# A macaron block on one core: a first feed-forward with skipped down products, and scales of h made on ScalarE

## The chip, the cores and the metric

The kernel runs on one core of a Trainium2 chip. The core has five engines that run their own instruction streams side by side: TensorE (PE, matrix products), VectorE (DVE), ScalarE (ACT), GpSimd (POOL) and SyncE (SP, which here issues the DMAs). They meet only at semaphores. The metric is the time of one execution on the device, in microseconds (us); the median of three runs counts.

## The reference

The input x is 4 x 2048 rows of 256 numbers. Three steps follow each other:

```
x = x + 0.5 * ffn(layernorm(x))        # first feed-forward
x = x + attention(layernorm(x))        # causal, one head of 256
x = x + 0.5 * ffn(layernorm(x))        # second feed-forward, same weights

ffn(z):       h = silu(q(z) @ q(w_gate).T) * (q(z) @ q(w_up).T)      # 704 columns
              return q(h) @ q(w_down).T                              # 256 columns
q(v):         per block of 16: scale = max(max|v| / 6, 1e-12)
              round |v| / scale to {0, .5, 1, 1.5, 2, 3, 4, 6}, times sign and scale
```

So each operand of a feed-forward product is quantised to a four-bit grid with a scale for every 16 numbers, and h, which is made in the kernel, must be quantised there as well.

## The kernel before, in words

The 8192 rows are 64 tiles of 128 rows, worked on as 32 pairs. Each feed-forward is a loop over the pairs. A tile n of it passes through these steps, each by an instruction of its own:

- TensorE multiplies the quantised, transposed x with the gate and up weights: 18 matmuls (L2023).
- ScalarE applies silu (L852). VectorE multiplies it with the up product to h (L1217), takes the maximum of every 16 (L1221), makes the scales (L1226) and their reciprocal (L1230).
- GpSimd multiplies h by the reciprocals (L648). ScalarE rounds in two steps (L859, L865), VectorE in a third (L1279).
- Once for a pair VectorE finds a power of two per row (L1238, L1244), its inverse (L1248), and multiplies the 2 x 44 scales of the pair by it (h_sp, L1252, one 128x88 instruction). The scaled scales are split into a high and a low f16 plane (L1264, L1269, L1274: h_sd, h_sh, h_sl). The x scales of a later pair lie beside them and are split in the same instructions, so that these are 128x120.
- VectorE multiplies codes and planes (h_q, L1287), SyncE transposes the result by DMA (h_T), TensorE makes the down product of 17 matmuls (L1980), and VectorE adds it to x (res, L1297).

Between these steps VectorE also works for the quantised x of later pairs: among them the reciprocal of the x scales (L1164), which releases GpSimd's product for x (L637, 128x512). ScalarE makes the means and squares of x (L813, L825).

No scheduler orders this: the order on each engine is that in which the functions `dve_pair`, `act_pair`, `pe_pair` and so on issue it, and a semaphore stands wherever one engine needs another. An engine that waits holds up all that is behind it in its stream.

On TensorE the gate/up product of tile n is followed by the down product of an earlier one, `down_after(n)`: four tiles back. It waits for the transposed h and for the residual add of the tile two before its own, since there are two banks for down products. In the second feed-forward three downs are left out of their places (`SKIPPED`, tiles 36, 44 and 52): the lag grows by one at each, there are eight buffers of transposed h from pair 18 on (`is_late`), and the downs left over follow after the loop, so seven in all.

In the first feed-forward VectorE and ScalarE also prepare the attention during the loop: three groups of z (`Z_PAIR`, from pairs 8, 16 and 24 on), and planes of the weights (`mv_scales`, `m_planes`, `wv_planes` after pairs 28, 29, 30). Behind its loop TensorE issues four products for the attention (`pe_aux`) between the last downs, and 28 filler matmuls (L1971) whose result nobody reads.

Of the kernel before, what the change touches and what calls it, by code (L numbers as in the profile page):

```python
# [5 lines left out]
def macaron_block_kernel(nc, x_in, wq_in, wk_in, wv_in, wg_in, wu_in, wd_in, out):  # L6
# [54 lines left out]
    with ctx:  # L61
# [111 lines left out]
        dy = carve(2 * F)  # L173
        dn = carve(2 * F, i16)
        FW = F + FR
        dq16 = carve(2 * 2 * FW, f16).rearrange("p (l t f) -> p l t f", l=2, t=2)
        wq_raw, wk_raw, wv_raw = (carve(KT * D) for _ in range(3))
        wqT, wkT = (carve(KT * D) for _ in range(2))
        NB1, NB2 = RT * XB, 2 * HB
        wam, wsc, wri, wsp, wsd = (carve(NB1) for _ in range(5))  # L180
        wsh, wsl = (carve(NB1, f16) for _ in range(2))
        dam, dsc, dri, dsp, dsd = (carve(NB2) for _ in range(5))
# [6 lines left out]
        mv_am, mv_exp, mv_gm, mv_pw, mv_in, mv_up = (carve(2) for _ in range(6))  # L189
        mv_wide, mv_T = (carve(2 * P, f16) for _ in range(2))  # L190
# [104 lines left out]
        Z_PAIR = [NP - 24 + 8 * g for g in range(Z_EARLY)]  # L295
# [119 lines left out]
        LEFT = down_lag(2 * NT - 1)  # L415
# [10 lines left out]
        def h_before(n):  # L426

            return max((m for m in range(n) if h_buffer(m) == h_buffer(n)), default=None)

# [102 lines left out]
        def _(sp):  # L532
# [36 lines left out]
            sp_z_T(Z_EARLY - 1)  # L569
# [304 lines left out]

        def act_x_c(q):
# [4 lines left out]
        def act_edge_pair(gp, p, odd, start=None, x2=True, x3=True, x4=True, z1=False, loaded=None):  # L880
# [5 lines left out]
            if start != 0:  # L886
                act_h_n(a - 1, 1)
            if x4:
# [18 lines left out]
        def act_pair(gp, p, odd, start=None, x2=True, x3=True, x4=True, z1=False, loaded=None):  # L907
# [3 lines left out]
            if start != 0:  # L911
                act_h_n(a - 1, 1)
            if loaded is not None:
# [230 lines left out]

        def dve_x_amax(q):
# [85 lines left out]

        def of_two(v):

            return v.rearrange("p (u b) -> p u b", u=2)
# [72 lines left out]
        def dve_edge_pair(gp, qd, p, odd, start=None, x2=True, x3=True, end=False, adds=False):  # L1307
# [14 lines left out]
            if start != 0:  # L1322
                dve_h_q(gp - 1, 1, quad(qd, 2 * odd - 3))
# [8 lines left out]
            dve_h_sp(gp)  # L1332
# [18 lines left out]
            dve_h_q(gp, 0, quad(qd, 2 * odd - 2))  # L1351

        def dve_pair(gp, qd, p, odd, start=None, x2=True, x3=True, end=False, adds=False):
# [3 lines left out]
            before = [h_transposed(a + t) if static else quad(qd, 2 * odd + t) for t in (-3, -2)]  # L1357
# [35 lines left out]
            dve_h_sp(gp)  # L1393
# [17 lines left out]
        def dve_last_pair(gp):  # L1411

            a = 2 * gp
            dve_h_q(gp - 1, 1, h_transposed(a - 3))
            dve_h_rin(a, 0)
            dve_res_of(down_after(a))
            dve_h(a + 1, 1)
            dve_h_amax(a + 1, 1)
            dve_h_s(a + 1, 1)
            dve_h_rin(a + 1, 1)  # L1420
            dve_h_max(gp)
            for m in range(2):
# [811 lines left out]
```

## Time and profile before

| | |
|---|---|
| runs | 1184.2, 1184.22, 1184.25 us; median 1184.22 |
| profiled execution | 1184.46 us, of which the span from first to last instruction is 1182.7 |
| granted TensorE clock | 1.00 |
| busy in the span | PE 1148.3 us (97%), DVE 973.3 (82%), ACT 789.7 (67%), POOL 533.8 (45%) |
| gate/up products, L2023 | 476.9 us on PE |
| down products, L1980 | 257.7 us on PE |
| filler matmuls, L1971 | 3.2 us on PE |
| first scores of the attention, L2058 | 393.02 us after the span's start |

The profile is of one execution. The shares are means over three stages that differ: up to about 393 us runs the first feed-forward, to about 833 us the attention, then the second feed-forward. VectorE's 82%, for instance, is a mean of stretches in which it has hardly a pause and of an attention in which it has many. So the rows further below are of single stretches.

### The profile page before, as it was taken

The numbers are of one execution on the slowest core, as the hardware profiler recorded it, in microseconds if no ns is written. First come the engines' busy times: TensorE is split into PE (matmuls) and PEld (weight loads), VectorE is DVE, ScalarE is ACT, GpSimd is POOL, SyncE is SP. The second block draws the span as 40 slices with busy tenths as digits, with TensorE's granted clock in tenths as the row PEclk, the third lists the DMA queues.
The fourth block names the chain that finished last, engine by engine and source line by source line (L and its number), as shares of the span: only waits on it lengthen the run. The fifth ranks groups of instructions, "written<-read, shape, count | busy, mean of one in ns | idle before, by whom it ended". The sixth has DMA issues, their size and how long they took to land.

```text
span 1182.7 us, 23593 instructions
## 1 busy us (share of the span) xinstructions
PE 1148.3 (97%) x7703; PEld 750.4 (63%) x7703; DVE 973.3 (82%) x2637; ACT 789.7 (67%) x1547; POOL 533.8 (45%) x534
## 2 busy tenths in 40 slices
PE   3899999999999999999999999999999999999998
PEld 2456666666666666776676667666666666666666
DVE  7999999999999775576548655663899999999996
ACT  6988888888866355445535443765678878888862
POOL 2454444454452245434444444444355545555531
PEclk9999999999999999999999999999999999999999
DMA  7666555655653565656475655656265556557555
GB/s 188 135 115 119 115 114 110 127 119 115 128 101 72 109 117 104 125 100 119 92 122 117 109 101 119 112 101 110 55 107 123 109 108 124 118 110 125 115 110 136
DMA packets 463596, 134.68 MB, mean 114 GB/s; under 512 B 442129, under 2 KB 462737, under 8 KB 463505
## 3 DMA queue, kind: packets, MB, share of 16 engines
q1 hardware_dynamic: 462416, 132.54, 58.4%
q10 hardware_dynamic: 1088, 1.05, 0.3%
q8 instruction: 42, 0.69, 0.2%
q14 instruction: 50, 0.40, 0.1%
HBM read 11.34 MB, written 8.39 MB: 17 GB/s over the span
## 4 chain that ended last, share of the span: by engine, by line
PE 61%; DVE 3%; issue 2%; ACT 1%; DMA 1%; POOL 1%; DVEq 0%; POOLq 0%; ACTq 0%
PE ps L2023 18%; PE ps L2070 13%; PE ps L2058 13%; PE ps L1980 11%; PE ps L2036 3%; PE ps L2043 3%; DMA arena<-arena 1%; DVE arena L1499 1%; POOL arena L683 0%; DVE arena L1486 0%; ACT arena L972 0%; PE ps L1971 0%; ACT arena L964 0%; DVE arena L1468 0%; DVE ps L1497 0%
## 5 line engine op out<-in xcount | busy, mean ns | idle before, releaser
L2023 PE MATMUL ps<-wguT,arena 128*128 128x512 f16 (+1 forms) x2304 | 476.9, 361 | 7.6 <-DVE arena L1217 3.5
L2023 PEld LDWEIGHTS ps<-wguT,arena 128*128 128x128 f16 x2304 | 224.8, 98 | 228.0 <-DMA wguT<-arena 3.9
L648 POOL TENSOR_TENSOR arena<-arena 128x704 f32<-128x704 f32 x128 | 193.4, 1511 | 206.7 <-DVE arena L1230 206.6
L1980 PE MATMUL ps<-wdT,arena 128*128 128x256 f16 x2176 | 257.7, 273 | 4.5 <-DMA arena<-arena 3.1
L1980 PEld LDWEIGHTS ps<-wdT,arena 128*128 128x128 f16 x2176 | 212.2, 98 | 44.1 <-DVE x_sb L1297 4.0
L683 POOL TENSOR_TENSOR arena<-arena 128x128 f16<-128x128 f32 (+7 forms) x64 | 143.9, 2248 | 207.4 <-ACT arena L972 115.5
L981 ACT ACTIVATE arena<-ps,arena,cst 128x128 f16<-128x128 f32 (+7 forms) x64 | 80.5, 1258 | 171.7 <-DVE arena L1504 171.6
L2070 PE MATMUL ps<-arena 128*128 128x256 f16 x1632 | 188.5, 273 | 0.3 <-DVE x_sb L1517 0.3
L2058 PE MATMUL ps<-arena 128*128 128x512 f16 (+3 forms) x960 | 187.1, 347 | 1.1 <-ACT arena L972 1.1
L2070 PEld LDWEIGHTS ps<-arena 128*128 128x128 f16 x1632 | 159.0, 98 | 24.6 <-DVE x_sb L1517 0.4
L859 ACT ACTIVATE arena<-arena 128x704 int16<-128x704 f32 x128 | 100.3, 784 | 83.7 <-POOL arena L648 83.4
L852 ACT ACTIVATE arena<-ps,cst 128x704 f32<-128x704 f32 x128 | 107.4, 839 | 62.9 <-PE ps L2023 57.6
L2058 PEld LDWEIGHTS ps<-arena 128*128 128x128 f16 x960 | 91.0, 98 | 88.4 <-ACT arena L972 2.3
L1217 DVE SCALAR_TENSOR_TENSOR arena<-ps,cst,arena 128x704 f32<-128x704 f32 x128 | 116.9, 913 | 21.3 <-PE ps L2023 7.7
L1499 DVE TENSOR_REDUCE arena<-ps 128x1 f32<-128x512 f32 (+3 forms) x160 | 96.1, 608 | 23.8 <-PE ps L2058 21.6
L1287 DVE TENSOR_TENSOR arena<-arena 128x1408 f16<-128x1408 f16 x128 | 113.8, 890 | 0.7 <-issue 0.3
L1221 DVE TENSOR_REDUCE arena<-arena 128x44 f32<-128x704 f32 x128 | 112.0, 875 | 0.2
L637 POOL TENSOR_TENSOR arena<-arena 128x512 f32<-128x512 f32 x64 | 68.9, 1077 | 94.0 <-DVE arena L1164 94.0
L865 ACT ACTIVATE arena<-arena 128x704 f16<-128x704 int16 x128 | 100.3, 784 | 2.4
L1486 DVE SCALAR_TENSOR_TENSOR arena<-ps,arena 128x512 f16<-128x512 f32 x64 | 43.8, 686 | 60.6 <-ACT arena L964 60.5
L972 ACT ACTIVATE arena<-ps,arena,cst 128x128 f32<-128x128 f32 (+7 forms) x64 | 80.1, 1251 | 9.6 <-POOL arena L683 9.6
L1517 DVE SCALAR_TENSOR_TENSOR x_sb<-ps,arena,x_sb 128x256 f32<-128x256 f32 x64 | 31.0, 484 | 58.5 <-PE ps L2070 56.7
(133 smaller groups left out, 1333.0 us busy)
## 6 DMA issues: line engine op xcount, KB each, us to landing
out_dram<-x_sb SPq DMA_DIRECT2D x32, 256.0 KB, 2.7
x_sb<-in_L_attn_x_dram SPq DMA_DIRECT2D x30, 256.0 KB, 3.4
arena<-arena SPq DMA_TRANSPOSE x385, 3.5
arena<-arena SPq DMA_DIRECT2D x8, 256.0 KB, 2.6
arena<-arena SPq DMA_DIRECT2D x4, 512.0 KB, 3.0
arena<-in_L_ffn_w_down_dram SPq DMA_DIRECT2D x1, 704.0 KB, 7.3
arena<-in_L_ffn_w_up_dram SPq DMA_DIRECT2D x1, 640.0 KB, 6.1
x_sb<-in_L_attn_x_dram ACTq DMA_DIRECT2D x2, 256.0 KB, 6.3
```

The source lines that it names most:

```text
L648: g.tensor_tensor(hy[u].rearrange("p (j b) -> p b j", j=BL), h[u].rearrange("p (b j) -> p b j", j=BL), hri[u].unsqueeze(2).to_broadcast([P ...
L683: nc.gpsimd.tensor_tensor(pq[k][1][:, 0:w], prob[:, 0:w], pq[k][0][:, 0:w], ALU.subtract).then_inc(p_lo, 1)
L852: nc.scalar.activation(sg[u], ps_gate[u], ACT.Silu, scale=cst[:, C_G:C_G + 1]).then_inc(h_silu, 1)
L859: nc.scalar.activation(hn[u], hy[u], ACT.Copy, scale=CELLS, bias=-0.5).then_inc(h_n, 1)
L1217: V.scalar_tensor_tensor(h[u], ps_up[u], cst[:, C_U:C_U + 1], sg[u], ALU.mult, ALU.mult).then_inc(h_h, 1)
L1221: V.tensor_reduce(ham[u], h[u].rearrange("p (b j) -> p b j", j=BL), axis=AX.X, op=ALU.max, apply_absolute_value=True).then_inc(h_amax, 1)
L1287: V.tensor_tensor(hq[u].rearrange("p (l j b) -> p l j b", l=2, j=BL), hc[u].rearrange("p (j b) -> p j b", j=BL).unsqueeze(1).to_broadcast( ...
L1499: m = V.tensor_reduce(scmax[:, c:c + 1], ps_s[:, c0 + c * GW:c0 + end], axis=AX.X, op=ALU.max)
L1980: i = nc.tensor.matmul(ps_dn[w % 2], hT[w][:, c * P:(c + 1) * P], wdT[:, k:k + FT + 2:FT + 1, :], start=(s == 0), stop=(s == len(DOWN_STEP ...
L2023: i = nc.tensor.matmul(psf[:, 1536 * u + lo:1536 * u + hi], xv[:, u, xl, kt, :], wguT[:, wl, lo // P:hi // P, kt, :], start=(s == 0), stop ...
L2058: m = nc.tensor.matmul(ps_s[:, c0:c0 + w], y[:, k, yl, qc:qc + P], zT[:, k, zl, k0:k0 + w], start=(s == 0), stop=(s == KT * 3 - 1))
L2070: m = nc.tensor.matmul(ps_o[out_bank(b, i)], pT[color(i)][pl][:, k, :], vs[:, vt, vl, :], start=(s == 0), stop=(s == len(steps) - 1))
```

## The change

Six things change together.

1. The first feed-forward skips downs at tiles 36 and 48, as the second does at its own three. The lag starts anew with each feed-forward. From pair 18 on there are eight buffers of transposed h in the first feed-forward too.
2. Room for those buffers: the places of some work areas are exchanged, and the attention's first copy of keys waits until the first feed-forward's downs are through.
3. The third group of z starts at pair 22 instead of 24, and the planes of the weights are made after pairs 24, 26 and 27.
4. The first feed-forward gets the last pair that the second has (`dve_last_pair`), with its residual adds placed differently. Six downs are left after TensorE's loop, with the four products for the attention between them. The fillers go.
5. TensorE's loop over pairs 4 to 27 of the first feed-forward is written out.
6. In both feed-forwards the pair's scales are scaled on ScalarE: two activations of 128x44 with a scale per row, behind `act_h_n` of the odd tile. In pairs 0, 1 and 31 of the first and in pair 31 of the second VectorE goes on doing it.

```diff
-        Z_PAIR = [NP - 24 + 8 * g for g in range(Z_EARLY)]
+        Z_PAIR = [NP - 24, NP - 16, NP - 10]
-        SKIPPED = tuple(NT + m for m in (36, 44, 52))
+        SKIPPED = (36, 48) + tuple(NT + m for m in (36, 44, 52))
         def is_late(gp):
-            return isinstance(gp, int) and gp - NP >= LATE
+            return isinstance(gp, int) and gp % NP >= LATE
         def down_lag(n):
-            return 4 + sum(m <= n for m in SKIPPED)
+            return 4 + sum(m <= n for m in SKIPPED if m // NT == n // NT)
...
             if b:
                 nc.sync.wait_ge(pv, b * TB)
+            else:
+                nc.sync.wait_ge(d_mm, NT)
...
+        def scales_on_act(gp):
+            return not isinstance(gp, int) or 2 <= gp % NP < NP - 1 or gp in (NP, NP + 1)
+        def act_h_sp(gp):
+            if scales_on_act(gp):
+                nc.scalar.wait_ge(h_in, gp + 1)
+                for u in range(2):
+                    i = nc.scalar.activation(hsp[:, u * HB:(u + 1) * HB], hs[u], ACT.Identity, scale=hin[:, u:u + 1])
+                i.then_inc(h_sp, 1)
...
             if start != 0:
                 act_h_n(a - 1, 1)
+                act_h_sp(gp - 1)
...
             dve_h_inv(gp)
-            dve_h_sp(gp)
+            if not scales_on_act(gp):
+                dve_h_sp(gp)
             if x3:
                 dve_x_rin(gp + 3)
             dve_h_sd(gp, x3)
...
-                for j in range(LEFT if first else 4, 4, -1):
+                for j in range(left_of(first), 0, -1):
                     pe_down(n - j, 0, 0)
-                pe_down(n - 4, n // 4 - 1, 0)
-                if not first:
-                    pe_aux(1, 1, NS - 1, ps_a0[1])
-                    pe.wait_ge(h_h, NT)
-                    pe_aux(2, 2, NS - 1, ps_a0[2])
-                pe_down(n - 3, n // 4 - 1, 1)
-                pe_down(n - 2, n // 4 - 1, 2, fill=0 if first else 28)
-                if not first:
-                    pe_aux(3, 3, NS - 1, ps_a0[3])
-                pe_down(n - 1, n // 4 - 1, 3)
+                    if not first and 3 <= j <= 6:
+                        u = 6 - j
+                        pe.wait_ge(h_h, NT - 1 + u // 2)
+                        pe_aux(u, u, NS - 1, ps_a0[u])
```

On VectorE, in every pair with x work of the first feed-forward, these are the instructions from the h of the next pair (x scales, h_pow, h_g, h_inv, then the scale product) to the maximum of that h. Before:

```order
L1217 SCALAR_TENSOR_TENSOR arena<-ps,cst,arena 128x704 [waits h_y,h_silu,up_product]
L1160 TENSOR_SCALAR arena<-arena 128x32 [waits x_amax]
L1244 TENSOR_SCALAR arena<-arena 128x2 [waits res_factor,h_max]
L1279 TENSOR_SCALAR arena<-arena 128x704 [waits h_codes]
L1248 TENSOR_SCALAR arena<-arena 128x2 [waits h_pow]
L1252 TENSOR_TENSOR arena<-arena 128x88 [waits h_inv]
L1164 RECIPROCAL arena<-arena 128x32 [waits x_scale]
L1264 SCALAR_TENSOR_TENSOR arena<-arena 128x120 [waits x_scale,h_sp]
L1221 TENSOR_REDUCE arena<-arena 128x44 [waits h_h]
```

On VectorE in the same place after the change:

```order
L1182 TENSOR_SCALAR arena<-arena 128x32 [waits x_amax]
L1262 TENSOR_SCALAR arena<-arena 128x2 [waits res_factor,h_max]
L1297 TENSOR_SCALAR arena<-arena 128x704 [waits h_codes]
L1266 TENSOR_SCALAR arena<-arena 128x2 [waits h_pow]
L1186 RECIPROCAL arena<-arena 128x32 [waits x_scale]
L1282 SCALAR_TENSOR_TENSOR arena<-arena 128x120 [waits x_scale,h_sp]
L1243 TENSOR_REDUCE arena<-arena 128x44 [waits h_h]
```

The scale product is gone, the x reciprocal has moved up into its place, and the h_sp for which the first split waits now comes from ScalarE.

On ScalarE, at the start of such a pair, between the silu of its first tile and the second rounding step of the tile before. Before:

```order
L852 ACTIVATE arena<-ps,cst 128x704 [waits h_h,gate_product]
L859 ACTIVATE arena<-arena 128x704 [waits h_codes,h_y]
L813 ACTIVATE arena<-x_sb 128x256 [waits x_mean_rstd,loaded_x2]
L813 ACTIVATE arena<-x_sb 128x256
L865 ACTIVATE arena<-arena 128x704 [waits h_q,h_cells]
```

On ScalarE in the same place after the change:

```order
L857 ACTIVATE arena<-ps,cst 128x704 [waits h_h,gate_product]
L864 ACTIVATE arena<-arena 128x704 [waits h_codes,h_y]
L888 ACTIVATE arena<-arena 128x44 [waits h_inv]
L888 ACTIVATE arena<-arena 128x44
L818 ACTIVATE arena<-x_sb 128x256 [waits x_mean_rstd,loaded_x2]
L818 ACTIVATE arena<-x_sb 128x256
L870 ACTIVATE arena<-arena 128x704 [waits h_q,h_cells]
```

The two scalings (L888) stand behind the first rounding step, which itself waits for GpSimd's h_y, and ahead of the means of x.

On TensorE, from the down that stands behind the last gate/up product of the first feed-forward to the first scores (L2036 and L2043 are the products for the attention). Before:

```order
L1980 MATMUL ps<-wdT,arena 128x256 [waits h_T3_landed,res_added]
L1980 MATMUL ps<-wdT,arena 128x256 x16
L2036 MATMUL ps<-arena,m_sb 128x512 [waits z_T_landed,h_h]
L2036 MATMUL ps<-arena,m_sb 128x512 x5
...
L1980 MATMUL ps<-wdT,arena 128x256 [waits h_T1_landed,res_added]
L1980 MATMUL ps<-wdT,arena 128x256 x16
L1971 MATMUL ps<-wguT,id 128x256 [waits res_added]
L1971 MATMUL ps<-wguT,id 128x256 x27
L1980 MATMUL ps<-wdT,arena 128x256 [waits h_T2_landed]
...
L2058 MATMUL ps<-arena 128x128 [waits aux_lo]
```

On TensorE in the same place after the change:

```order
L2000 MATMUL ps<-wdT,arena 128x256 [waits h_T1_landed,res_added]
L2000 MATMUL ps<-wdT,arena 128x256 x16
L2000 MATMUL ps<-wdT,arena 128x256 [waits h_T2_landed,res_added]
L2000 MATMUL ps<-wdT,arena 128x256 x16
L2056 MATMUL ps<-arena,m_sb 128x512 [waits z_T_landed,h_h]
L2056 MATMUL ps<-arena,m_sb 128x512 x5
L2000 MATMUL ps<-wdT,arena 128x256 [waits h_T3_landed,res_added]
...
L2000 MATMUL ps<-wdT,arena 128x256 [waits h_T7_landed,res_added]
L2000 MATMUL ps<-wdT,arena 128x256 x16
L2078 MATMUL ps<-arena 128x128 [waits aux_lo]
```

Behind the last gate/up product stand seven downs instead of five (the first of them belongs to the loop), the products for the attention lie between other downs, and L1971 is gone.

## Rows read from the trace of the kernel before

**Rows 1.** Busy time by stretch: stretch, length, PE, PEld, DVE, ACT, POOL, clock, DMA, GB/s.

```profile
200.00:300.00 100.00, 99.29 (x645) 62.83 (x643) 96.80 (x261) 82.66 (x184) 47.49 (x60) 1.00 0.60 119
898.40:1164.40 266.00, 266.00 (x1706) 166.71 (x1705) 258.51 (x666) 209.11 (x466) 131.01 (x140) 1.00 0.58 115
70.50:376.20 305.70, 304.59 (x1963) 191.75 (x1962) 294.02 (x794) 243.07 (x514) 140.77 (x172) 1.00 0.59 114
```

**Rows 2.** Timeline, one pair: start, duration, engine, line, operation, tiles, [idle before, releaser].

```profile
292.70 0.42 DVE L1230 RECIPROCAL arena<-arena 128x44 f32<-128x44 f32 x1
...
293.20 1.51 POOL L648 TENSOR_TENSOR arena<-arena 128x704 f32<-128x704 f32 x1 [1.98 <-DVE arena L1230]
...
294.74 0.79 ACT L859 ACTIVATE arena<-arena 128x704 int16<-128x704 f32 x1 [1.97 <-POOL arena L648]
...
295.19 0.25 DVE L1252 TENSOR_TENSOR arena<-arena 128x88 f32<-128x88 f32 x1
295.35 0.34 DVE L1164 RECIPROCAL arena<-arena 128x32 f32<-128x32 f32 x1
295.44 0.40 ACT L813 ACTIVATE arena<-x_sb 128x256 bf16<-128x256 f32 x1
295.62 0.22 DVE L1264 SCALAR_TENSOR_TENSOR arena<-arena 128x120 f32<-128x120 f32 x1
...
295.78 1.08 POOL L637 TENSOR_TENSOR arena<-arena 128x512 f32<-128x512 f32 x1 [1.07 <-DVE arena L1164]
...
297.57 0.18 DVE L1226 TENSOR_SCALAR arena<-arena 128x44 f32<-128x44 f32 x1
...
297.78 0.28 ACT L873 ACTIVATE arena<-arena,cst 128x2 f32<-128x2 f32 x1
```

**Rows 3.** Timeline of VectorE: h of tiles 55, 57 and 63.

```profile
331.60 0.85 DVE L1217 SCALAR_TENSOR_TENSOR arena<-ps,cst,arena 128x704 f32<-128x704 f32 x1
...
341.80 0.85 DVE L1217 SCALAR_TENSOR_TENSOR arena<-ps,cst,arena 128x704 f32<-128x704 f32 x1
...
376.24 0.85 DVE L1217 SCALAR_TENSOR_TENSOR arena<-ps,cst,arena 128x704 f32<-128x704 f32 x1
```

**Rows 4.** Timeline of TensorE: a down product in the first feed-forward.

```profile
276.12 2.03 PE L1980 MATMUL ps<-wdT,arena 128*128 128x256 f16 x17 [0.71 <-DVE x_sb L1297]
```

**Rows 5.** Timeline of VectorE and GpSimd, first pairs of the second feed-forward.

```profile
833.10 1.51 POOL L648 TENSOR_TENSOR arena<-arena 128x704 f32<-128x704 f32 x1 [1.79 <-DVE arena L1230]
...
833.54 1.05 DVE L1252 TENSOR_TENSOR arena<-arena 128x88 f32<-128x88 f32 x1
...
836.85 1.07 POOL L637 TENSOR_TENSOR arena<-arena 128x512 f32<-128x512 f32 x1 [2.25 <-DVE arena L1164]
...
837.62 0.50 DVE L1279 TENSOR_SCALAR arena<-arena 128x704 int16<-128x704 int16 x1
```

**Rows 6.** VectorE by line, 70:377: count, busy, mean ns, idle before, releasers.

```profile
L1217 DVE SCALAR_TENSOR_TENSOR arena<-ps,cst,arena 128x704 f32<-128x704 f32 x57 | 51.6, 906 | 8.0 <-issue 7.1 <-PE ps L2023 0.7
```

**Rows 7.** VectorE by line, 898:1165.

```profile
L1217 DVE SCALAR_TENSOR_TENSOR arena<-ps,cst,arena 128x704 f32<-128x704 f32 x51 | 47.0, 922 | 3.7 <-PE ps L2023 3.4
...
L1226 DVE TENSOR_SCALAR arena<-arena 128x44 f32<-128x44 f32 x50 | 17.8, 357 | 0.9
```

**Rows 8.** Timeline of TensorE, end of the first feed-forward.

```profile
368.28 2.02 PE L1980 MATMUL ps<-wdT,arena 128*128 128x256 f16 x17
370.14 3.73 PE L2023 MATMUL ps<-wguT,arena 128*128 128x512 f16 x18
373.70 2.02 PE L1980 MATMUL ps<-wdT,arena 128*128 128x256 f16 x17
...
393.02 0.50 PE L2058 MATMUL ps<-arena 128*128 128x128 f16 x6
```

**Rows 9.** TensorE by line, 376:394.

```profile
L1980 PE MATMUL ps<-wdT,arena 128*128 128x256 f16 x68 | 8.1, 272 | 1.3 <-DMA arena<-arena 1.3
...
L1971 PE MATMUL ps<-wguT,id 128*128 128x256 f16 x28 | 3.2, 273 | 0.0
```

More of the change, by code:

```diff
@@ L173, in macaron_block_kernel @@
         dy = carve(2 * F)
+        NB1, NB2 = RT * XB, 2 * HB
+        dam, dsc, dri, dsp, dsd = (carve(NB2) for _ in range(5))
+        wv_raw, wqT = (carve(KT * D) for _ in range(2))
+        mv_am, mv_exp, mv_gm, mv_pw, mv_in, mv_up = (carve(2) for _ in range(6))
+        mv_wide, mv_T = (carve(2 * P, f16) for _ in range(2))
         dn = carve(2 * F, i16)
@@ L428, in h_before @@
             return max((m for m in range(n) if h_buffer(m) == h_buffer(n)), default=None)
+        BEHIND = NT // 4 - sum(h_buffer(n) == 0 for n in range(NT))
         def fc_buffer(gp, odd):
@@ L1143, in macaron_block_kernel, with of_two @@
         V = nc.vector
+        def of_two(v):
+            return v.rearrange("p (u b) -> p u b", u=2)
         def dve_x_amax(q):
@@ L1356, in dve_pair @@
             static = isinstance(gp, int)
-            before = [h_transposed(a + t) if static else quad(qd, 2 * odd + t) for t in (-3, -2)]
+            before = [h_transposed(a + t) if static else quad(qd - BEHIND, 2 * odd + t) for t in (-3, -2)]
             def res_part(u):
@@ L1392, in dve_pair @@
             dve_h_inv(gp)
-            dve_h_sp(gp)
+            if not scales_on_act(gp):
+                dve_h_sp(gp)
             if x3:
@@ L1411, in dve_last_pair @@
         def dve_last_pair(gp):
-            a = 2 * gp
+            a, left = 2 * gp, left_of(gp + 1 - NP)
+            early = gp < NP
+            if early:
+                dve_res_of(down_after(a))
             dve_h_q(gp - 1, 1, h_transposed(a - 3))
             dve_h_rin(a, 0)
-            dve_res_of(down_after(a))
+            if not early:
+                dve_res_of(down_after(a))
             dve_h(a + 1, 1)
             dve_h_amax(a + 1, 1)
+            if early:
+                dve_res_of(a + 1 - left)
             dve_h_s(a + 1, 1)
@@ L1421, in dve_last_pair @@
             dve_h_max(gp)
-            for m in range(2):
-                dve_res_of(a + 1 - LEFT + m)
+            if not early:
+                dve_res_of(a + 1 - left)
+            dve_res_of(a + 2 - left)
             dve_h_pow(gp)
@@ L1430, in dve_last_pair @@
             dve_h_sl(gp, False)
-            dve_res_of(a + 3 - LEFT)
+            dve_res_of(a + 3 - left)
             dve_h_q(gp, 0, h_transposed(a - 2))
@@ L1434, in dve_last_pair @@
             dve_h_q(gp, 1, h_transposed(a - 1))
-            for n in range(a + 4 - LEFT, a + 2):
-                dve_res_of(n)
         def dve_z_bn(g, col, half):
@@ L1928, in _ @@
                 for k in range(NP - tail_pairs(first, NP - LATE), NP):
-                    if first and k == NP - 1:
+                    if k < NP - 1:
+                        dve_pair(first + k, (first + k) // 2, k, k % 2, x2=(k < NP - 2), x3=(k < NP - 3))
+                    else:
                         dve_last_pair(first + k)
-                        continue
-                    dve_pair(first + k, (first + k) // 2, k, k % 2, x2=(k < NP - 2), x3=(k < NP - 3), end=(k == NP - 1))
                     if not first and k in (MV_PAIR, MV_PAIR + 1):
@@ L1936, in _ @@
                         mv_exponents()
-                    if not first and k == NP - 4:
+                    if not first and k == NP - 8:
                         mv_scales()
-                    if not first and k == NP - 3:
+                    if not first and k == NP - 6:
                         m_planes()
-                    if not first and k == NP - 2:
+                    if not first and k == NP - 5:
                         wv_planes()
@@ L1954, in _ @@
                                 dve_z_lo(g, half)
[L1955 to L1956 removed]
                 n = 2 * (first + NP)
[L1958 to L1962 removed]
+                for m in range(n + 2 - left_of(first), n):
+                    dve_res_of(m)
                     if not first:
[L1964 removed]
+                        for u in {n - 4: (0, 1), n - 3: (2, 3)}.get(m, ()):
                             dve_aux_lo(u, u, NS - 1, 0, ps_a0[u])
```

41 lines of the change are left out of this document (12 added, 29 removed).

## The prediction

> **What bounds the kernel now.** I read the busy time by stretch first, then one pair of tiles instruction by instruction, then the idle time of VectorE by line, last the end of the first feed-forward. In the steady part of either feed-forward TensorE is busy almost throughout: 99.29 of 100 us in the middle of the first, 304.59 of 305.7 from tile 7 to tile 63, 266.00 of 266.00 from tile 77 to tile 127 [rows 1]. So TensorE sets the pace, but VectorE is close behind: 96.80 of 100 us, 294.02 of 305.7, 258.51 of 266.00. A change that shortens TensorE's list can give little before VectorE is the later one, and a change that lengthens VectorE's round can cost at once.
>
> One tile on TensorE is a gate/up product of 3.56 us (370.14 to 373.70) and a down product of 1.86 us (368.28 to 370.14) [rows 8], so a pair takes 10.84 us. VectorE's own round in a pair without extra work is 10.20 us: the h of tile 55 begins at 331.60, that of tile 57 at 341.80 [rows 3]. The margin in such a pair is 0.64 us. The pairs that also make z or planes take longer on VectorE, which is why its mean is higher. TensorE can't run far ahead of it, as a down product waits for the residual add of two tiles before: the row at 276.12 began 0.71 us late for VectorE's add [rows 4].
>
> **The change: TensorE's list.** Two downs are skipped at tiles 36 and 48 and paid after the loop; the count of matmuls stays. What goes is at the end of the first feed-forward. From the end of the last gate/up product (373.70) to the first scores of the attention (393.02) pass 19.3 us [rows 8]. Of these 1.3 are waits for the transposed h and 3.2 the 28 filler matmuls [rows 9], so 14.8 are work that stays. After the change the two skipped downs are added: 14.8 + 2 x 1.86 = 18.5 us if nothing waits in between. If TensorE goes on setting the pace, its loop is 3.7 us shorter and the tail 0.8 us shorter: 4.5 us gained at most. The earlier third z group, the moved planes and the new buffer places cost nothing of their own: the same instructions run in the same feed-forward, before the last pair, except half a z plane (0.6 us of VectorE) that now comes before tile 63's h. The unrolled loop issues the same products. I put nothing on it, and at most 1 us either way.
>
> **The change: the scales on ScalarE.** This counts in pairs 2 to 30 of both feed-forwards. Take the pair at 292.70, and count from R, the start of its second reciprocal [rows 2]. Before: VectorE reaches the scale product (128x88) at R+2.49, then the x reciprocal, and the first split of the scales (L1264) at R+2.92, without a wait. Meanwhile GpSimd starts on h at R+0.50 (293.20), ScalarE rounds that product from R+2.04 (294.74), and its next instruction starts at R+2.74 (295.44).
>
> After: the two 128x44 scalings stand right there, at R+2.74, and the split waits for them. A 128x2 activation takes 0.28 us, a 128x256 one 0.40 [rows 2]; 128x44 should be near 0.31. The activations there overlap by 0.09 (0.79 long, next after 0.70), so two take 0.53 us; the bounds by those two rows are 0.47 and 0.71. They end at R+3.27, and with the 0.08 us from VectorE's reciprocal to GpSimd's start as the price of a signal, the split starts at R+3.35 rather than R+2.92: 0.43 us later (bounds 0.37 to 0.61), though VectorE has one instruction less to do. Behind that waiting split stand VectorE's maximum of the next tile's h, the residual add, the other splits and h_q: the whole round moves, and with it the add for which TensorE waits. Could it be free? Only where VectorE would have waited in that stretch anyway, which it does in few pairs (below).
>
> There is a second part. The x reciprocal moves up into the place of the scale product, R+2.49, and GpSimd's x product (L637) follows its start by 0.43 us and lasts 1.08 [rows 2]: R+2.92 to R+4.00. Before, the split began just ahead of that product; now it falls into its middle. What that does is seen where the attention hands over to the second feed-forward: the 128x88 scale product, two operands in SBUF, started at 833.54 inside a GpSimd product (833.10 to 834.61) and took 1.05 us instead of 0.25, ending with it; a rounding begun at 837.62 inside L637 took 0.50 instead of 0.34 and ended 0.20 us after it [rows 5, 2]. So while GpSimd works, such an instruction of VectorE makes no progress until 0.27 to 0.14 us before GpSimd's recorded end. For the split, which reads SBUF twice, that is R+3.73 to R+3.86, or 0.81 to 0.94 late; I take 0.82, from the row with two operands. The bounds are 0.43 (no block) and 1.08 (released at GpSimd's end). No row of before shows this form of instruction against GpSimd, which keeps the first bound alive.
>
> The Trainium skill, page "SBUF — State Buffer", section "SBUF: two separate sides", says that VectorE and GpSimd share a port pair as an exclusive lock, taken by a VectorE instruction with two SBUF inputs when GpSimd reads SBUF, for the whole instruction. The rows at 833 and 837 agree; by that rule the split is blocked too. By the page "ScalarE: Activation LUTs", section "What ACT_TABLE_LOAD costs", an estimate for the two scalings is 0.54 us, against the 0.53 of the rows.
>
> **The sum.** A plain round of VectorE becomes 10.20 + 0.82 = 11.02 us, more than TensorE's 10.84: VectorE now sets the pace. In the first feed-forward, from the h of tile 7 to that of tile 63, lie the splits of 26 pairs with x work and 2 without: 26 x 0.82 + 2 x 0.43 = 22.2. Pair 2 adds 0.8, the z half 0.6. VectorE has waits that take some of it up: 8.0 us before h in this stretch [rows 6]. So 22.2 + 0.8 + 0.6 - 8.0 = +15.6 us for the h of tile 63. The gain of the skips is lost, since TensorE waits instead. Behind it the tail is 0.8 shorter; but the last product used to end 2.54 us before that h (376.24 against 373.70) [rows 3, 8], and with VectorE setting the pace it ends nearer to it, by something between 0 and 2.54. So -0.8 to +1.7; I take the middle, +0.5. First feed-forward: +16.1.
>
> In the second, 25 pairs from tile 77 to tile 127, 23 with x work: 23 x 0.82 + 2 x 0.43 = 19.7. To be taken up: 3.7 us of waiting before h, and the scale step L1226, which takes 0.357 in the mean of 50 where an undisturbed one takes 0.18, so 8.9 us, that a later VectorE no longer spends [rows 7, 2]. 19.7 - 12.6 = +7.1.
>
> The profiled execution took 1184.46 us, its span and 1.8 us around it; the median of the runs is 1184.22, so 0.24 goes off. 1184.46 + 16.1 + 7.1 - 0.24 = 1207.4; I say 1207. Its own range is 1200 to 1213: with 0.7 late per pair it is some 6 us less, with 0.94 some 6 more.
>
> **Rivals.** First: ScalarE is late, but GpSimd does not block the split. Then 0.43 a pair: a plain round is 10.63, under TensorE's 10.84, and what is left comes of the pairs with extra work. First feed-forward 28 x 0.43 + 0.4 + 0.6 - 8.0 + 0.5 = +5.5; second 25 x 0.43 = 10.8 against 12.6 to be taken up, so 0 to 1.5. About 1191. For it: no row shows the split blocked. Against: L637 is read and written in SBUF as L648 is.
>
> Second, on the other side: VectorE is relieved as it is meant to be. If ScalarE's scalings are ready when VectorE gets to the split, VectorE's round is 0.16 us shorter (the step from 295.19 to 295.35 [rows 2]), TensorE sets the pace throughout, the skips shorten the loop, and the tail's waits and fillers are gone. 4.5 us gained: 1179.7. It decides from the point where the scalings start 0.59 us earlier against VectorE's round than I place them (0.43 for no loss, 0.16 for the step saved). The waits before h [rows 6] speak for it: where VectorE is late by such a wait, ScalarE has the time. Against it: in the pair shown nothing waits between R and the split.
>
> Third: the waits are mostly taken up and cancel the gain, within 0.2% (2.4 us, about what a measurement of this kernel tells from no change): 1181.9 to 1186.6.
>
> **How the numbers follow.** The chances: forecast 0.50, ScalarE late without the block 0.20, relieved 0.21, cancelled 0.09. So faster 0.21, within 0.2% 0.09, slower 0.70. The range reaches from 1180, which leaves out half of the relieved case, to 1213: about 2 in 10 outside.
>
> **What would show it.** In the profile after, the first split (L1282) has idle time before it in nearly every pair, released by ScalarE's L888, of 0.5 to 0.7 us, and a duration of 0.6 rather than 0.22 while L637 runs. The h of every second tile comes 11.0 us apart. TensorE's down products wait for the residual add (L1315) in most pairs, no longer in few. The first scores (L2078) come near 409 instead of 393.02, with no filler before them, and the second feed-forward has some 7 us of idle TensorE. If the split is not stretched, the first rival holds; if it does not wait at all, or the scores come before 393, the forecast is wrong in its sign.

## The result, and the profile after

The changed kernel takes 1219.16 us (median of 4 runs, 1218.71 to 1219.67) against 1184.21 us for the kernel before: a ratio of 1.0296, 95% interval 1.0278 to 1.0313. It is slower by 35 us. Forecast were 1207 us, in a range from 1180 to 1213.

The profiled execution has a span of 1216.8 us, 34.1 more than before. Busy time by stretch, from the h of tile 7 to that of tile 63 in the first feed-forward and of tile 77 to tile 127 in the second (columns as in rows 1):

```profile
71.28:397.01 325.73, 308.75 (x1930) 188.61 (x1928) 302.43 (x768) 254.57 (x568) 143.64 (x172) 0.98 0.58 107
921.33:1198.66 277.33, 268.32 (x1695) 164.00 (x1694) 256.24 (x641) 217.32 (x509) 120.69 (x139) 1.00 0.55 110
```

Against [rows 1] the stretches are 20.0 and 11.3 us longer, and TensorE is idle for 17.0 and 9.0 us in them where it had 1.1 and nothing. VectorE is not fully busy either: 23 and 21 us of idle time, though it is the engine that everybody waits for; before, it had 12 and 7. Where that time stands is seen in one pair of the changed kernel, the counterpart of [rows 2]:

```profile
330.32 0.42 DVE L1252 RECIPROCAL arena<-arena 128x44 f32<-128x44 f32 x1
...
330.82 1.52 POOL L653 TENSOR_TENSOR arena<-arena 128x704 f32<-128x704 f32 x1 [1.99 <-DVE arena L1252]
...
332.37 0.79 ACT L864 ACTIVATE arena<-arena 128x704 int16<-128x704 f32 x1 [1.98 <-POOL arena L653]
...
332.68 0.34 DVE L1186 RECIPROCAL arena<-arena 128x32 f32<-128x32 f32 x1
333.07 0.54 ACT L888 ACTIVATE arena<-arena 128x44 f32<-128x44 f32 x2
333.10 1.07 POOL L642 TENSOR_TENSOR arena<-arena 128x512 f32<-128x512 f32 x1 [0.77 <-DVE arena L1186]
...
333.64 0.67 DVE L1282 SCALAR_TENSOR_TENSOR arena<-arena 128x120 f32<-128x120 f32 x1 [0.61 <-ACT arena L888]
```

With R at 330.32, the two scalings on ScalarE run from R+2.75 to R+3.29 (0.54 us), and the first split starts at R+3.32 after 0.61 us of idle time. It then takes 0.67 us instead of the 0.22 of [rows 2] and ends at 334.31, 0.14 us after GpSimd's x product (334.17). By line, first stretch, and then second (columns as in rows 6):

```profile
L1239 DVE SCALAR_TENSOR_TENSOR arena<-ps,cst,arena 128x704 f32<-128x704 f32 x57 | 51.2, 898 | 4.7 <-issue 4.5
...
L1282 DVE SCALAR_TENSOR_TENSOR arena<-arena 128x120 f32<-128x120 f32 (+1 forms) x28 | 19.4, 694 | 16.1 <-ACT arena L888 16.1
```

```profile
L1239 DVE SCALAR_TENSOR_TENSOR arena<-ps,cst,arena 128x704 f32<-128x704 f32 x51 | 45.8, 897 | 0.6 <-PE ps L2043 0.6
...
L1282 DVE SCALAR_TENSOR_TENSOR arena<-arena 128x120 f32<-128x120 f32 (+1 forms) x25 | 16.1, 642 | 16.5 <-ACT arena L888 16.5
L1248 DVE TENSOR_SCALAR arena<-arena 128x44 f32<-128x44 f32 x51 | 9.2, 180 | 0.9
```

The split waits for ScalarE 16.1 us in the first stretch and 16.5 in the second, and its duration is three times what it was. The scale step L1248, which was stretched to 0.357 in the second feed-forward [rows 7], is at its undisturbed 0.18: that is the part which a later VectorE gave back. The round of a plain pair and the end of the first feed-forward:

```profile
82.31 0.85 DVE L1239 SCALAR_TENSOR_TENSOR arena<-ps,cst,arena 128x704 f32<-128x704 f32 x1
...
93.34 0.85 DVE L1239 SCALAR_TENSOR_TENSOR arena<-ps,cst,arena 128x704 f32<-128x704 f32 x1
...
397.01 0.85 DVE L1239 SCALAR_TENSOR_TENSOR arena<-ps,cst,arena 128x704 f32<-128x704 f32 x1
```

```profile
390.85 3.73 PE L2043 MATMUL ps<-wguT,arena 128*128 128x512 f16 x18
394.41 3.88 PE L2000 MATMUL ps<-wdT,arena 128*128 128x256 f16 x34
...
412.10 2.02 PE L2000 MATMUL ps<-wdT,arena 128*128 128x256 f16 x17 [1.17 <-DMA arena<-arena]
413.95 0.50 PE L2078 MATMUL ps<-arena 128*128 128x128 f16 x6
```

A plain pair takes 11.03 us (82.31 to 93.34) where it took 10.20 [rows 3] and TensorE needs 10.84. The fillers are gone, but the last down still waits 1.17 us for its transposed h. In all of the kernel TensorE's downs wait for the residual add 22 times, where the kernel before has 3 such waits, 1.4 us in all, one of them in [rows 4] (waits: what waited, for what, us in total, times, longest):

```profile
PE ps L2000 <- DVE x_sb L1315: 22.8, 22, 3.2
```

So VectorE has fewer instructions and is later. The span's 34.1 us divide like this, by the starts of h and of the first scores in both profiles:

| stretch | forecast | measured |
|---|---|---|
| to the h of tile 63 (376.24, now 397.01) | +15.6 | +20.8 |
| from there to the first scores (393.02, now 413.95) | +0.5 | +0.2 |
| attention and the first pairs of the second feed-forward, to tile 77 | 0 | +1.9 |
| tile 77 to tile 127 | +7.1 | +11.3 |
| behind | 0 | -0.1 |

### The profile page after: what moved, and what is told of

Same layout as the page of the kernel before. It is cut to its first block and busy times, and to the rows that moved or that the text cites. A ratio compares the mean times of both kernels' runs of the same rounds, so it can differ in the third digit from the quotient of the medians.

```text
span 1216.8 us, 23522 instructions
## 1 busy us (share of the span) xinstructions
PE 1158.4 (95%) x7675; PEld 746.8 (61%) x7675; DVE 975.9 (80%) x2577; ACT 814.2 (67%) x1667; POOL 525.0 (43%) x534
## 5 line engine op out<-in xcount | busy, mean ns | idle before, releaser
L2043 PE MATMUL ps<-wguT,arena 128*128 128x512 f16 (+1 forms) x2304 | 479.5, 363 | 7.6 <-DVE arena L1239 3.0
L2043 PEld LDWEIGHTS ps<-wguT,arena 128*128 128x128 f16 x2304 | 225.7, 98 | 231.1 <-issue 4.5
L2000 PE MATMUL ps<-wdT,arena 128*128 128x256 f16 x2176 | 261.2, 275 | 28.6 <-DVE x_sb L1315 22.8
L642 POOL TENSOR_TENSOR arena<-arena 128x512 f32<-128x512 f32 x64 | 68.6, 1071 | 75.0 <-DVE arena L1186 75.0
```

The costliest lines, as they stand in the source:

```text
L2000: i = nc.tensor.matmul(ps_dn[w % 2], hT[w][:, c * P:(c + 1) * P], wdT[:, k:k + FT + 2:FT + 1, :], start=(s == 0), stop=(s == len(DOWN_STEP ...
L2043: i = nc.tensor.matmul(psf[:, 1536 * u + lo:1536 * u + hi], xv[:, u, xl, kt, :], wguT[:, wl, lo // P:hi // P, kt, :], start=(s == 0), stop ...
```

## The experiments

Theory: the split's wait for ScalarE and GpSimd's block of it are the whole loss, and the skipped downs bring nothing as long as VectorE sets the pace. Rivals: the skips, buffers and moved planes cost something themselves; ScalarE's added load delays everything, without anyone waiting for the scales; the long split has nothing to do with GpSimd.

**The scales back on VectorE (e1), and only the scales moved (e2).**

```diff
# e1, against the changed kernel
-            return not isinstance(gp, int) or 2 <= gp % NP < NP - 1 or gp in (NP, NP + 1)
+            return False
# e2, against the kernel before: scales_on_act and act_h_sp added, and
             if start != 0:
                 act_h_n(a - 1, 1)
+                act_h_sp(gp - 1)
-            dve_h_sp(gp)
+            if not scales_on_act(gp):
+                dve_h_sp(gp)
```

> The changed kernel with the pair's scales scaled on VectorE everywhere, as before; the skipped downs, the eight buffers, the moved z group and the new end of the first feed-forward stay. Theory (the wait for ScalarE and GpSimd's block make the whole loss): no idle time before the first split, it lasts 0.22 us, both feed-forwards are back, and the new end gives at most 4.5 us, less where VectorE's own extra work sets the pace: 1180 to 1184, I say 1182; first scores near 391. Rival (a part of the first feed-forward's 21 us comes of the skips, the buffers or the moved planes): the time stays over 1190, with the first scores over 398.

> The kernel before with nothing changed but the scales, which ScalarE scales in the same pairs. Theory: the same loss as the whole change, 1217 to 1221, first scores at 411 to 416, second feed-forward as in the changed kernel. Rival (the skips and moves carry part of the loss of the first feed-forward): clearly less, 1200 to 1210.

e1 took 1185.48 us (ratio to before 1.0009, interval 0.9999 to 1.0018), with the first scores at 393.70; e2 took 1214.93 (1.0256, 1.0238 to 1.0273), with the scores at 411.20. The scales alone carry 30.5 of the 35 us, and without them the rest of the change is worth nothing that can be measured. Both numbers miss the theory's ranges: e1 lies 1.5 us above its range, as the skips gave no gain, and e2 2.1 us below, as some 4 us of the loss are not in it. Which of the moved parts that is, e7 and e10 tell.

**The two parts of the loss apart (e3, e4).** In e3 the x reciprocal, which releases GpSimd's x product, comes behind the split, with ScalarE's part as changed. In e4 ScalarE does nothing new, and the x reciprocal of the kernel before comes two places earlier.

```diff
# e3, against the changed kernel
-            if x3:
-                dve_x_rin(gp + 3)
             dve_h_sd(gp, x3)
+            if x3:
+                dve_x_rin(gp + 3)
# e4, against the kernel before
+            if x3:
+                dve_x_rin(gp + 3)
             dve_h_inv(gp)
             dve_h_sp(gp)
-            if x3:
-                dve_x_rin(gp + 3)
             dve_h_sd(gp, x3)
```

> The changed kernel with the x reciprocal one place later on VectorE, behind the first split instead of ahead of it, so that GpSimd's x product cannot start before the split. ScalarE's part is untouched. Theory of the block: the split lasts 0.22 us again instead of 0.67, its wait grows to about 0.86 since the reciprocal no longer fills it, a plain pair takes 10.9 us instead of 11.03, in all 6 to 8 us less than the changed kernel: 1211 to 1213. Rival (the split is long because of the wait for ScalarE, not because of GpSimd): it stays near 0.67 us and the reciprocal comes on top, 0.27 a pair, about 1230.

> The kernel before with the x reciprocal two places earlier on VectorE, ahead of the inverse (L1248), all else as before: no work and no wait on ScalarE is added, but GpSimd's x product now starts about when the scale product or the split does. Theory of the block: the inverse, the scale product or the split is stretched to 0.7 to 1.1 us by GpSimd, the plain round grows by 0.6 to 0.8, and the kernel takes 1200 to 1215. Rival (the loss is the wait for ScalarE alone): 1182 to 1187, no instruction of VectorE stretched there.

e3 took 1208.50 us (1.0202, 1.0185 to 1.0219), 2.5 under its range, and e4 1214.38 (1.0253, 1.0235 to 1.027), inside its own. In e3 the split is short again, and its wait longer. By line, 70 to 398 us:

```profile
L1282 DVE SCALAR_TENSOR_TENSOR arena<-arena 128x120 f32<-128x120 f32 (+1 forms) x29 | 8.1, 280 | 22.7 <-ACT arena L888 22.7
```

So the long duration belongs to GpSimd's product, and without it the change still costs 24 us, by the wait for ScalarE with the reciprocal behind it, and by the moved work (e10, below). The changed kernel shows the same by itself: two of its splits in this stretch are in pairs without x work, with no product of GpSimd beside them. By line and form, 70 to 398 us:

```profile
L1282 DVE SCALAR_TENSOR_TENSOR arena<-arena 128x120 f32<-128x120 f32 x26 | 18.9, 728 | 14.3 <-ACT arena L888 14.3
...
L1282 DVE SCALAR_TENSOR_TENSOR arena<-arena 128x88 f32<-128x88 f32 x2 | 0.5, 250 | 1.8 <-ACT arena L888 1.8
```

The two wait for ScalarE as the others do, and last 0.25 us. In e4, timeline of one pair:

```profile
88.42 0.35 DVE L1164 RECIPROCAL arena<-arena 128x32 f32<-128x32 f32 x1
...
88.83 0.25 DVE L1252 TENSOR_TENSOR arena<-arena 128x88 f32<-128x88 f32 x1
88.85 1.16 POOL L637 TENSOR_TENSOR arena<-arena 128x512 f32<-128x512 f32 x1 [0.71 <-DVE arena L1164]
89.11 1.02 DVE L1264 SCALAR_TENSOR_TENSOR arena<-arena 128x120 f32<-128x120 f32 x1
```

The scale product begins just ahead of GpSimd and keeps its 0.25 us; the split begins inside GpSimd's product and lasts 1.02 us, to 0.12 us after that product's recorded end. With no work on ScalarE at all this costs 30 us, as much as e2: the h of tile 37 begins at 242.00 in e2 and at 242.25 in e4, that of tile 127 at 1194.91 and 1194.66. The two parts don't add up. The wait for ScalarE lies inside the time for which GpSimd would hold the split, and the later of the two sets the round: in the changed kernel a split that waits 0.60 us lasts 0.67 (at 89.61), and one that waits 0.37 lasts 0.91 (at 285.72).

**ScalarE's load without the wait (e5).**

```diff
# against the kernel before
             if start != 0:
                 act_h_n(a - 1, 1)
+                act_unread()      # two activations of 128x44 from constants, to a place that nobody reads
```

> The kernel before, and on ScalarE two more activations of 128x44 in every pair from 2 on, at the place where the changed kernel scales the scales; they read constants and nobody reads what they write, so no engine waits for them. Theory (the wait and GpSimd's block make the loss, not ScalarE's load): 1184 to 1187. Rival (0.45 us more a pair on ScalarE delays silu and the rounding, and so all engines): 1195 or more.

e5 took 1189.11 us (1.0037, 1.0023 to 1.0051): 4.7 us, between the two ranges. The load is not free. The waits of e5, where L1286 is the third rounding step on VectorE and L866 the second on ScalarE:

```profile
DVE arena L1286 <- ACT arena L866: 12.9, 46, 0.4
```

The second rounding step on ScalarE comes later behind the two activations, and VectorE waits for it 46 times, up to 0.4 us. But the loss is a sixth of what the scales cost in e2.

**The split behind other work (e6, e11).** If wait and block are the loss, it must go when the split is issued later, with something useful ahead of it.

```diff
# e6, against the changed kernel; e11 is the same on e2, with dve_h_s between dve_h_sd and dve_h_sh
             if x3:
                 dve_x_rin(gp + 3)
-            dve_h_sd(gp, x3)
             if not end:
                 dve_h_amax(a + 2, 0)
             res_part(1)
...
+            dve_h_sd(gp, x3)
             dve_h_sh(gp, x3)
-            if not end:
-                dve_h_g(a + 1, 1)
             dve_h_sl(gp, x3)
             if not end:
                 dve_h_s(a + 2, 0)
             dve_h_q(gp, 0, before[1])
+            if not end:
+                dve_h_g(a + 1, 1)
```

> The changed kernel with VectorE's three splits moved behind the next tile's maximum (0.87 us) and the residual add (0.47), and the rounding of the odd tile behind the product of the even one. The scales stay on ScalarE and the x reciprocal stays where the change put it. Theory: the splits now come at 3.9 us after the second reciprocal, when ScalarE has delivered (3.35) and GpSimd's x product has let go (3.8): no wait and no stretch, VectorE's plain round falls to about 10.0, TensorE sets the pace in both feed-forwards. That gives e1's time less what VectorE saves in the pairs with extra work: 1180 to 1184. Rival (ScalarE's order or load holds the pair whatever VectorE does): 1195 or more, with the wait turned up at the rounding or at h.

> e2 (the kernel before with the scales on ScalarE) with VectorE's splits moved behind the next tile's maximum and the residual add, and the rounding of the odd tile behind the product of the even one. Theory (e2's 30 us are the split's wait and its block, and nothing else): all of it goes, 1183 to 1186. Rival (ScalarE's load, 4.7 us in e5, remains without the skips): 1188 to 1190.

e6 took 1185.27 us (1.0006, 0.9996 to 1.0016), 1.3 above its range and near e1, and e11 1182.60 (0.9987, 0.9977 to 0.9996), 0.4 under its own. All of the 30 us is gone in both, with the scales still on ScalarE. The timeline of e6:

```profile
87.03 0.34 DVE L1186 RECIPROCAL arena<-arena 128x32 f32<-128x32 f32 x1
87.29 0.83 DVE L1243 TENSOR_REDUCE arena<-arena 128x44 f32<-128x704 f32 x1
...
87.45 1.08 POOL L642 TENSOR_TENSOR arena<-arena 128x512 f32<-128x512 f32 x1 [0.77 <-DVE arena L1186]
...
88.03 0.47 DVE L1315 SCALAR_TENSOR_TENSOR x_sb<-ps,arena,x_sb 128x256 f32<-128x256 f32 x1
88.42 0.27 DVE L1282 SCALAR_TENSOR_TENSOR arena<-arena 128x120 f32<-128x120 f32 x1
```

The maximum and the residual add run beside GpSimd's x product (87.45 to 88.53) at their usual durations, and the split follows without a pause; it begins 0.11 us before the product ends and takes 0.27. The load that cost 4.7 us in e5 can't be seen in these times either. The likely reason is that the rounding that waited for it in e5 has moved back as well; no run moves the rounding alone, and none has the later split with the scales on VectorE, so what the new order is worth by itself is open.

**Where the skips' gain is (e7, e10).** e7 is e1, e10 the changed kernel, each with the third z group and the planes at their old places.

```diff
-        Z_PAIR = [NP - 24, NP - 16, NP - 10]
+        Z_PAIR = [NP - 24, NP - 16, NP - 8]
-                    if not first and k == NP - 8:
+                    if not first and k == NP - 4:
                         mv_scales()
-                    if not first and k == NP - 6:
+                    if not first and k == NP - 3:
                         m_planes()
-                    if not first and k == NP - 5:
+                    if not first and k == NP - 2:
                         wv_planes()
...
             sp_h_T(NT - 1, 3)
+            sp_z_T(Z_EARLY - 1)
```

> As e1 (scales on VectorE), and the third z group and the planes of the weights back at pairs 24, 28, 29 and 30. Skipped downs, eight buffers and the new end stay. Theory: e1 was 1.2 us ahead at tile 43 by the skips and lost it in pairs 23 to 28, where the moved planes lie; put back they cost less, and 1181 to 1183.5 come out. Rival (VectorE's extra work sets the pace of the first feed-forward wherever it lies): 1184 to 1186, as e1.

> The changed kernel with the third z group and the planes back at pairs 24, 28, 29 and 30, all else as changed. Theory (the 4 us by which the whole change is dearer than the scales alone in e2 are VectorE's moved extra work, as e1 against e7 showed with 2.2): 1215 to 1217.5. Rival (they come of the skips, the buffers or the clock): 1218.5 to 1220.

e7 took 1183.29 us (0.9991, 0.9981 to 1.0001), e10 1215.73 (1.0267, 1.025 to 1.0284). The old places are worth 2.2 us without the scales and 3.4 with them. e10 comes within 0.8 us of e2, so the part of the loss that is not in the scales lies in the moved work. What the skips and the new end give is at most about 1 us of the 4.5, and e7's interval still takes in no change. The h of tile 63 comes 0.4 us later in e7 (376.65) than in the kernel before and the first scores 0.9 earlier (392.08), so what there is lies in the tail. The middle of the first feed-forward reads

```profile
200.00:300.00 100.00, 98.66 (x627) 60.93 (x625) 97.53 (x262) 83.37 (x186) 47.69 (x60) 1.00 0.65 121
```

TensorE is busy for less time than in [rows 1] and VectorE for more: the likely reading is that TensorE's list is shorter there, and VectorE sets the pace instead.

**The second feed-forward without loops (e8).** In the first feed-forward VectorE's and ScalarE's instructions for the pairs are written out; in the second those of pairs 2 to 17 are a loop. e8 writes them out.

```diff
# against the changed kernel; the same on ScalarE
-                if first:
-                    with dve.Fori(0, (NP - 2 - tail_pairs(first, NP - LATE)) // 4) as i:
...
-                for k in range(NP - tail_pairs(first, NP - LATE), NP):
+                for k in range(2, NP):
```

> The changed kernel with the loops over the pairs of the second feed-forward written out on VectorE and ScalarE, as they are in the first. Theory: in the loop a pair took 11.27 us in the mean, written out 11.03, so 16 pairs give 3 to 4.5 us less: 1214.5 to 1216. Rival (the difference lies in the second feed-forward's other work): 1219, with 11.27 us pairs.

e8 took 1216.18 us (1.0268, 1.0251 to 1.0285), 3.0 less than the changed kernel, 0.2 above the expected range. Pairs 7 to 18 of the second feed-forward take 11.10 us in the mean (920.41 to 1053.62 in twelve pairs) instead of 11.27 (921.33 to 1056.55). In the kernel before they took TensorE's 10.84, so there the loop's cost was hidden.

**A version that beats both (e9).** e6 and e7 together, with the next tile's scale step between first and second split.

```diff
# against e6, beside the old places of e7
             dve_h_sd(gp, x3)
+            if not end:
+                dve_h_s(a + 2, 0)
             dve_h_sh(gp, x3)
             dve_h_sl(gp, x3)
-            if not end:
-                dve_h_s(a + 2, 0)
             dve_h_q(gp, 0, before[1])
```

> e6 and e7 together, with the scale step of the next tile between the first and the second split: scales on ScalarE, splits behind the next tile's maximum and the residual add, planes and third z group at their old places, two downs skipped in the first feed-forward. Theory (nobody waits for ScalarE there any more, and VectorE's round is up to 0.1 us shorter than in e7, which counts in the 14 pairs from 18 on in which VectorE sets the pace): 1181.5 to 1183.3, under the kernel before by 0.1 to 0.25%. Rival (ScalarE's 0.45 us a pair, worth 4.7 us in e5, come through at the rounding): 1185 to 1188.

e9 took 1182.01 us (0.9982, 0.9973 to 0.9991), 2.3 less than the kernel before and 37 less than the changed one. It differs from e11 by the skips, the new end and what came with them, and their intervals overlap: most of the gain is in e11 already, the scales on ScalarE with the later split.

## Why the prediction was right and where it was wrong

**The split, right.** The wait (0.6 to 0.7 us in most pairs, forecast 0.5 to 0.7), ScalarE's price (0.54, forecast 0.53), the block by L642 and the duration of the blocked split (0.67, forecast 0.6) and the plain pair of 11.03 (forecast 11.02) came as worked out. The first rival, ScalarE late without a block, is out by the durations in the changed kernel, e3 and e4: the row at 89.11 is the form of instruction that no row of before showed against GpSimd. The Trainium skill, page "SBUF — State Buffer", section "SBUF: two separate sides", has it as its rule that a VectorE instruction with two SBUF inputs is locked out while a GpSimd instruction that reads SBUF and began first runs; these runs agree: 1.02 us in e4, 0.22 in [rows 2]. (Of the two rows that the prediction set beside it, the rounding at 837.62 has one input, so it shows a block but not this rule.) The second rival, VectorE relieved, needed the scalings 0.59 us earlier against VectorE's round; e6 and e11 reach that from the other side, with 1.3 us of other work (0.83 and 0.47) ahead of the split. Its price would not have come in full: e9, where VectorE waits for the scales a single time (0.9 us), gained 2.3 us of the 4.5. And the skips' 4.5 us were hardly there to lose: with the scales back on VectorE at most about 1 us shows (e7). One sign missed: the downs wait for the residual add not in most pairs but 22 times, for up to 3.2 us.

**"VectorE has waits that take some of it up: 8.0 us", the largest miss in the first feed-forward.** Of these 8.0 [rows 6] 4.7 are still there after the change, so 3.3 were taken up. The three longest stand where ScalarE has z work: before tile 44 the wait is 1.42 us where it was 1.43, before tile 28 1.12 where it was 1.67, and the 1.71 before tile 60 are 1.12 before tile 56, as the third z group has moved. What keeps them is seen before the h of tile 28. Timeline of ScalarE and VectorE, the kernel before:

```profile
176.16 0.85 ACT L852 ACTIVATE arena<-ps,cst 128x704 f32<-128x704 f32 x1 [1.29 <-PE ps L2023]
...
183.82 0.83 ACT L852 ACTIVATE arena<-ps,cst 128x704 f32<-128x704 f32 x1
...
184.74 0.95 DVE L1217 SCALAR_TENSOR_TENSOR arena<-ps,cst,arena 128x704 f32<-128x704 f32 x1 [1.67 <-issue]
```

The same place in the changed kernel:

```profile
178.16 0.79 ACT L864 ACTIVATE arena<-arena 128x704 int16<-128x704 f32 x1 [0.98 <-POOL arena L653]
178.85 0.54 ACT L888 ACTIVATE arena<-arena 128x44 f32<-128x44 f32 x2
...
188.59 0.83 ACT L857 ACTIVATE arena<-ps,cst 128x704 f32<-128x704 f32 x1
...
189.50 0.95 DVE L1239 SCALAR_TENSOR_TENSOR arena<-ps,cst,arena 128x704 f32<-128x704 f32 x1 [1.12 <-issue]
```

In both, VectorE waits for a silu that ends a run of ScalarE without a pause (z work included). Before, that run began at 176.16 when TensorE's product was ready, whatever VectorE did; a VectorE that came later would have found the silu done. After, it begins at 178.16 with the rounding of GpSimd's product, which VectorE's own second reciprocal releases, and it has the two scalings in it. So when VectorE gets later, this run gets later with it, and most of the wait stays. That is a reading of the trace, which no run tests. The forecast took the waits as given by TensorE. For the longest of them that was wrong in the kernel before already, as the run ahead of tile 60 began there with a rounding behind VectorE's reciprocal at 352.77 and GpSimd's product:

```profile
354.81 0.79 ACT L859 ACTIVATE arena<-arena 128x704 int16<-128x704 f32 x1 [1.36 <-POOL arena L648]
...
359.32 0.95 DVE L1217 SCALAR_TENSOR_TENSOR arena<-ps,cst,arena 128x704 f32<-128x704 f32 x1 [1.71 <-issue]
```

**"The z half 0.6", and the moved planes that "cost nothing of their own".** They cost 3.4 us in the changed kernel (e10): 2.0 to the h of tile 63 and 1.5 more to the first scores (410.40 in e10). The reason given, the same instructions before the last pair, left out what they stand beside. The pair that makes the last planes, and then the three pairs to the h of tile 63, in the changed kernel (columns as in rows 1):

```profile
349.71:363.13 13.42, 11.02 (x67) 6.75 (x66) 11.83 (x29) 9.80 (x17) 5.01 (x6) 0.93 0.46 74
363.13:397.01 33.88, 33.88 (x217) 21.21 (x216) 30.29 (x75) 18.53 (x31) 10.12 (x7) 0.98 0.44 81
```

TensorE loses 2.4 us in that pair, all in one wait for VectorE's residual add, and is then busy without a pause, so nothing makes the loss up. With the old places it ends its loop 4.0 us earlier (the last product at 390.38 against 394.41). e10 moves the z group and the planes together, so which of them costs how much is not shown.

**"19.7 - 12.6 = +7.1" for the second feed-forward.** It was 11.3 from tile 77 on. What could be taken up was near: the wait before h fell from 3.7 to 0.6 and the scale step from 17.8 us to 9.2, so 11.7 of the 12.6. The added part was too small. In the loop the split waits 0.68 us, not 0.61, and the rest of VectorE's round is longer too; I took both from the first feed-forward, where the pairs are written out. e8 puts the loop at 3.0 us, 2.0 of it from tile 77 on. The pairs ahead of tile 77 were not in the sum at all: 1.9 us with the attention.

**The tail.** The halfway value of +0.5 was near in size (+0.2) for a wrong reason: the last product ended 2.60 us before the h of tile 63, no nearer than the 2.54 of before, and the tail did not get shorter, as the last down waited 1.17 us for the transposed h. With the old places (e10) that wait is not there, and the first scores come 15.43 us after the h of tile 63 instead of 16.94.

So the sign, the mechanism and the price per pair held, and the terms of the sum around them failed. In the span 34.1 us came where 23.2 were forecast, 10.9 too few: 5.2 to the h of tile 63, 1.9 from the first scores to tile 77 and 4.2 behind it, less 0.3 in the tail. Of the 5.2, 4.7 are waits that took nothing up and 1.4 the moved work (2.0 against the 0.6 in the sum). Against these stand pairs 6 to 8, where TensorE had set the pace at 10.84: there the h came only 0.7 us later in three pairs instead of 2.5. The rest, under 1 us, no row assigns. Outside the span the profiled executions agree, with 1.9 and 1.8 us; the medians differ by 0.85 us more than the spans mainly because the profiled execution of the changed kernel lies 0.45 under its median and that of the kernel before 0.25 above.

## What to carry to other kernels

Before a step is moved from the engine that is nearly the bound to an idle one, count not only the time it saves but also when its result will be ready and what stands behind the instruction that reads it; here 0.16 us of saved work cost 0.83 a plain pair (11.03 against 10.20), and putting 1.3 us of work that was there anyway ahead of the reader made the move free. A wait takes up a delay only as long as the chain that ends in it does not start at the delayed engine itself. And what moves up on one engine releases others earlier: look for what GpSimd's next instruction will then lie beside.

## What the runs showed of the hardware

GpSimd's hold on VectorE's instructions depends on who begins first, within a few hundredths of a microsecond: in e4 a scale product that began at 88.83, 0.02 us ahead of GpSimd's at 88.85, kept its 0.25 us, and GpSimd's own product grew from 1.08 to 1.16; the split at 89.11 grew from 0.22 to 1.02. In all pairs of e4 GpSimd's product has a median of 1.16 us, against 1.08 before. A maximum over 128x704 and the residual add from PSUM ran beside the same GpSimd product at 0.83 and 0.47 us (e6).

TensorE's clock fell in places of the changed kernel after longer waits, which the kernel before did not have. Timeline of TensorE, a down behind a wait of 3.16 us, and the stretch around it:

```profile
323.21 3.47 PE L2000 MATMUL ps<-wdT,arena 128*128 128x256 f16 x17 [3.16 <-DVE x_sb L1315]
```

```profile
320.00:340.00 20.00, 16.84 (x100) 10.45 (x100) 18.62 (x57) 16.63 (x41) 11.13 (x16) 0.91 0.58 120
```

The 17 matmuls took 3.47 us instead of 2.03, at a granted clock of 0.91 in that stretch, so part of it at the lower level of 1.2 GHz. It cost next to nothing: in e8, whose first feed-forward is the same, the same down began after a wait of 3.12 us, took 2.03 at a clock of 1.00, and the h of tile 63 came 20.6 us later than before, against 20.8 in the changed kernel. So a wait of this length does not bring the clock down each time, and where TensorE waits for another engine, a lower clock need not show in the time.
